# Folding the exponentials' sums of the large attention with accumulating DMAs

### Which function is being tuned?

```python
def pam(x, wq, bq, wk, bk, wv, bv, gamma):
    N, Cc, H, W = x.shape
    L = H * W                                    # 4096
    xf = x.reshape(N, Cc, L)
    q = jnp.einsum('oc,ncl->nlo', wq, xf) + bq
    k = jnp.einsum('oc,ncl->nol', wk, xf) + bk[:, None]
    energy = jnp.einsum('nlo,nom->nlm', q, k)    # N x 4096 x 4096
    attn = jax.nn.softmax(energy, axis=-1)
    v = jnp.einsum('oc,ncl->nol', wv, xf) + bv[:, None]
    out = jnp.einsum('ncm,nlm->ncl', v, attn).reshape(N, Cc, H, W)
    return gamma * out + x
```

### What does the change do?

Groups 0, 3, 4 and 7 now leave two slots and the other four groups one: twelve slots, in three sets of four. After group 4 POOL's queue issues a DMA that adds slots 4 to 7 to slots 0 to 3 in place, after group 7 another that adds slots 8 to 11 (1,048,576 bytes each, on 128 partitions). Before each, POOL waits until the additions that made the slots are done, before the second also for the first DMA to land. TensorE waits for the second DMA and multiplies four slots with `ones` in place of ten. Its order (`PE_STEP1`) is as it was. The four kept slots alternate between two halves of `quads`; the eight others lie in `qall` and are written anew each step, once their fold has landed.

```diff
--- before.py
+++ after.py
@@ -53,10 +53,11 @@
 UNIT_TAPS = (2, 10, 17)
 GROUPS = TILES[1] // GROUP
 
-DUO_GROUPS = (2, 5)
+DUO_GROUPS = (0, 3, 4, 7)
 SLOT = [g + sum(d < g for d in DUO_GROUPS) for g in range(GROUPS)]
 SLOTS = GROUPS + len(DUO_GROUPS)
-SLOT_RING = GROUPS + NCH
+KEPT = 4
+FOLD_AFTER = (4, 7)
 PAIRS = (TILES[0] // 2, TILES[1] // 2)
 PAIRS_ALL = (PAIRS[0] + PAIRS[1]) * NCH
 EXPS = (PAIRS[0], TILES[1])
@@ -320,6 +321,7 @@
         quad_ready = sem("quad_ready")
         odd_duo_ready = sem("odd_duo_ready")
         odd_quad_ready = sem("odd_quad_ready")
+        folded = [sem(f"folded{i}") for i in range(SLOTS // KEPT - 1)]
         ones_done = sem("ones_done")
         norm1_step = sem("norm1_step")
         half0_ready = sem("half0_ready")
@@ -435,14 +437,20 @@
         def slots(c, i, n=1):
 
 
-            i = (c * SLOTS + i) % SLOT_RING
-            return quads[:, i:i + n, :] if i < GROUPS else spill[:, i - GROUPS:i - GROUPS + n, :]
-
-        def slots_free(b, c, g):
-
-
-            i = c * SLOTS + SLOT[g] + (g in DUO_GROUPS) - SLOT_RING
-            return b * NCH + i // SLOTS + 1 + 1 if i >= 0 else 0
+            if i < KEPT:
+                return quads[:, KEPT * (c % 2) + i:KEPT * (c % 2) + i + n, :]
+            return spill[:, i - KEPT:i - KEPT + n, :]
+
+        def slots_free(engine, b, c, g):
+
+
+            if SLOT[g] < KEPT:
+                if c >= 2:
+
+                    engine.wait_ge(ones_done, b * NCH + (c - 2) + 1 + 1)
+            elif c:
+
+                engine.wait_ge(folded[SLOT[g] // KEPT - 1], 16 * (b * NCH + c))
 
         def units_beside(c, t):
 
@@ -593,9 +601,7 @@
                 halves = probs[:, slot:slot + 2, :], probs[:, slot + 2:slot + 4, :]
 
                 pool.wait_ge(exp_done, exp_no(b, 1, c, GROUP * (g + 1) + 2))
-                if slots_free(b, c, g):
-
-                    pool.wait_ge(ones_done, slots_free(b, c, g))
+                slots_free(pool, b, c, g)
                 if g in DUO_GROUPS:
                     nc.gpsimd.tensor_tensor(slots(c, SLOT[g], 2), *halves, ALU.add).then_inc(duo_ready, 1)
                     return
@@ -607,6 +613,26 @@
                 pool.wait_ge(duo_ready, at + 1 + 2)
                 nc.gpsimd.tensor_tensor(slots(c, SLOT[g])[:, 0, :], duos[:, 0, :], duos[:, 1, :],
                                         ALU.add).then_inc(quad_ready, 1)
+
+            def fold_slots(b, c, i):
+
+
+                whole, at = c < NCH - 1, FOLD_AFTER[i]
+                late = at if whole else at - at % 2
+
+                pool.wait_ge(duo_ready, group_no(b, c, late) + 1 + 2)
+
+                pool.wait_ge(quad_ready, quad_no(b, c, late + 1))
+                if not whole:
+
+                    pool.wait_ge(odd_duo_ready, b * (GROUPS // 2) + (at + 1) // 2)
+
+                    pool.wait_ge(odd_quad_ready, b * DVE_QUADS + sum(g not in DUO_GROUPS for g in range(1, at + 1, 2)))
+                if i:
+
+                    pool.wait_ge(folded[i - 1], 16 * (b * NCH + c + 1))
+                nc.gpsimd.dma_start(slots(c, 0, KEPT), slots(c, KEPT * (i + 1), KEPT), accum_op=ALU.add)\
+                    .then_inc(folded[i], 16)
 
             def divide(b, c):
 
@@ -649,6 +675,9 @@
                 for c in range(NCH):
                     for g in range(0, GROUPS, 1 if c < NCH - 1 else 2):
                         quad(b, c, g)
+                        for i in range(len(FOLD_AFTER)):
+                            if (FOLD_AFTER[i] == g if c < NCH - 1 else FOLD_AFTER[i] // 2 == g // 2):
+                                fold_slots(b, c, i)
 
         @block.tensor
         def _(pe):
@@ -815,19 +844,9 @@
             def sum_quads(b, c):
 
 
-                whole = c < NCH - 1
-
-                pe.wait_ge(duo_ready, group_no(b, c, GROUPS - 1 if whole else GROUPS - 2) + 1 + 2)
-
-                pe.wait_ge(quad_ready, quad_no(b, c, GROUPS))
-                if not whole:
-
-                    pe.wait_ge(odd_duo_ready, (b + 1) * (GROUPS // 2))
-
-                    pe.wait_ge(odd_quad_ready, (b + 1) * DVE_QUADS)
-                for g in range(SLOTS):
-                    j = 32 * (g % 4)
-                    last = mm(sum_bank(c)[j:j + 32, :], ones[:, :], slots(c, g)[:, 0, :], start=(g < 4), stop=(g >= SLOTS - 4))
+                pe.wait_ge(folded[-1], 16 * (b * NCH + c + 1))
+                for i in range(KEPT):
+                    last = mm(sum_bank(c)[32 * i:32 * i + 32, :], ones[:, :], slots(c, i)[:, 0, :])
                 last.then_inc(ones_done, 1)
 
             def total(b, c):
@@ -1500,7 +1519,7 @@
                 slot, at = GROUP * (g % 2), b * (GROUPS // 2) + g // 2
                 halves = probs[:, slot:slot + 2, :], probs[:, slot + 2:slot + 4, :]
 
-                dve.wait_ge(ones_done, slots_free(b, NCH - 1, g))
+                slots_free(dve, b, NCH - 1, g)
                 if g in DUO_GROUPS:
                     v.tensor_tensor(slots(NCH - 1, SLOT[g], 2), *halves, ALU.add).then_inc(odd_duo_ready, 1)
                     return
```

### What did one profiled run look like?

How to read it: one execution, slowest core, us unless ns; L and a number is a source line. 1 busy time by engine, 2 the same in 40 slices (tenths; PEclk the granted TensorE clock), 3 DMA queues, 4 the chain that set the end, 5 groups by cost and what they waited for, 6 DMA issues and landing times.

```text
span 892.8 us, 15551 instructions; the slowest of 8 cores (889.5 to 892.8 us)
## 1 busy us (share of the span) xinstructions
PE 839.5 (94%) x6100; PEld 385.5 (43%) x6100; DVE 659.1 (74%) x1190; ACT 529.0 (59%) x880; POOL 527.2 (59%) x321
## 2 busy tenths in 40 slices
PE   5899999899999999989989999998999999999997
PEld 2344465443333333334654445654433333333364
DVE  8678555788898889746676874577888889885542
ACT  6377633366676667664645774344776667667533
POOL 7522333289989999963310323344989898998400
PEclk9699999889999999999998999997999999999998
DMA  5000000000000000000000000000000000000001
GB/s 112 0 1 1 1 24 1 1 1 2 1 1 2 14 1 2 1 1 12 16 20 13 1 1 0 1 1 1 2 1 1 1 2 2 1 1 2 1 12 35
DMA packets 3448, 6.62 MB, mean 7 GB/s; under 512 B 1200, under 2 KB 1456, under 8 KB 3376
## 3 DMA queue, kind: packets, MB, share of 16 engines
q1 hardware_dynamic: 3152, 5.60, 2.7%
q10 hardware_dynamic: 224, 0.04, 0.0%
HBM read 3.54 MB, written 2.10 MB: 6 GB/s over the span
## 4 chain that ended last, share of the span: by engine, by line
PE 74%; DVE 16%; ACT 5%; issue 3%; POOL 1%; DMA 0%; ACTq 0%; DVEq 0%
PE work L656 30%; PE acc L656 28%; PE ring L656 16%; DVE mx L1476 7%; ACT probs L1237 3%; DVE mx L1532 2%; DVE mx_cols L1492 1%; DVE y_pad L1602 1%; DVE c_pad L1605 1%; DVE keys L1747 1%; PE acc L990 1%; DVE pooled L1739 0%; DMA wi<-in_w_in 0%; DVE pooled L1511 0%; ACT coarse L1157 0%
## 5 line engine op out<-in xcount | busy, mean ns | idle before, releaser
L1237 ACT ACTIVATE probs<-work 128x512 f32<-128x512 f32 x512 | 282.3, 596 | 136.8 <-PE work L656 128.4
L656 PE MATMUL acc<-probs,pt_ct 64*64 64x512 f32 x2048 | 291.5, 604 | 12.7 <-ACT probs L1237 11.7
L1476 DVE TENSOR_REDUCE mx<-ring 128x1 f32<-128x512 f32 x368 | 240.2, 680 | 67.1 <-PE ring L656 65.4
L605 POOL TENSOR_TENSOR duos<-probs 128x1024 f32<-128x1024 f32 x90 | 211.9, 2354 | 65.9 <-ACT probs L1237 50.3
L656 PE MATMUL work<-x_in,keys 64*64 64x512 bf16 x1024 | 164.3, 386 | 2.7 <-ACT probs L1237 1.3
L656 PE MATMUL ring<-keys,x_in 64*64 64x512 bf16 (+1 forms) x672 | 135.1, 398 | 2.5 <-DVE keys L1795 1.1
L1476 DVE TENSOR_REDUCE mx<-work 128x1 f32<-128x512 f32 x144 | 97.7, 678 | 14.1 <-PE work L656 13.5
L656 PEld LDWEIGHTS acc<-probs,pt_ct 64*64 64x64 f32 x2048 | 82.3, 133 | 46.8 <-ACT probs L1237 36.8
L656 PEld LDWEIGHTS work<-x_in,keys 64*64 64x64 bf16 x1024 | 58.0, 107 | 101.0 <-ACT probs L1237 47.5
L1532 DVE TENSOR_REDUCE mx<-ring 128x1 f32<-128x512 f32 x116 | 76.3, 687 | 18.2 <-PE ring L656 17.4
L656 PE MATMUL work<-y_pad,w 128*128 128x512 f32 x288 | 85.6, 432 | 2.2 <-DVE y_pad L1585 2.2
(11 more groups left out here) (179 smaller groups left out, 1088.5 us busy)
## 6 DMA issues: line engine op xcount, KB each, us to landing
x_in<-in_x SPq DMA_DIRECT2D x8, 256.0 KB, 4.2
out<-quads SPq DMA_DIRECT2D x16, 128.0 KB, 2.3
pc<-in_w_c SPq DMA_DIRECT2D x1, 576.0 KB, 5.8
pc<-in_w_c2p SPq DMA_DIRECT2D x1, 288.0 KB, 6.0
pc<-in_w_c2c SPq DMA_DIRECT2D x1, 288.0 KB, 6.8
idn<-in_ident SPq DMA_DIRECT2D x1, 64.0 KB, 5.9
wi<-in_w_in ACTq DMA_DIRECT2D x1, 32.0 KB, 4.2
proj_v<-in_w_v SPq DMA_DIRECT2D x2, 16.0 KB, 4.6
```

The lines of the kernel that those rows point to most:

```text
L605: nc.gpsimd.tensor_tensor(duos[:, :, :], *halves, ALU.add).then_inc(duo_ready, 1)
L656: return nc.tensor.matmul(o, a, r, start=start, stop=stop)
L1237: nc.scalar.activation(probs[:, t % 8, :], score_bank(c, t), ACT.Exp).then_inc(exp_done, 1)
L1476: v.tensor_reduce(mx[:, par, lt, kc:kc + 1], bank, AX.X, ALU.max).then_inc(max_done, 1)
```

### How fast was the old version?

| | before |
|---|---|
| median time | 894.93 us |
| profiled execution's own time | 894.6 us |
| span of its slowest core | 892.8 us (889.5 to 892.8 on all cores) |
| TensorE (PE) busy | 94% |
| VectorE (DVE) | 74% |
| ScalarE (ACT) | 59% |
| POOL | 59% |
| chain that ended last | PE 74%, DVE 16%, ACT 5% |

### What was expected?

TensorE was taken to bound the kernel inside the large attention: 895 us, plus 14 waits of 5.5 us (77 us), less 29 us of saved work, is +48 us, so 943 us, range 890 to 1000.

### Did it help?

The kernel now needs 8.8% more time.

The changed kernel takes 974.03 us (median) against 894.94 us before, in the same comparison: a ratio of 1.088, 95% interval 1.087 to 1.090, or +79 us. The profiled execution spans 970.5 us on its slowest core, 77.7 us more than before. Some executions of either kernel are slower because the cores of one die show a lower clock (up to 991.5 us before, 1022.2 us after); ratios are those of the fast ones alone.

A forecast was written before the change was run, and what follows sets the result against it.

The forecast's parts named there:

- The gain: TensorE in the large attention: ten slots to four removes two of three rounds, 1.8 us a step, 29 us over 16 steps.
- POOL comes out even: POOL, each step: two second additions of 1.27 us saved against two DMA issues of about 1 us each.
- Where the wait arises: TensorE's sums, place unchanged: group 7 ends at 265.82, slots wanted at 269.58, slack 3.8 us for the second fold.
- How long the fold takes: Second fold, 1.05 MB: 7.5 us as a plain copy including latency and issue, 8 to 12 us when accumulating.
- How often and how long TensorE waits: TensorE before the sums: 4 to 8 us in each of 14 steps, 5.5 us taken; each image's last step behind a convolution.
- The clock: TensorE behind its waits: the forecast has no clock term, only 77 us of waits less 29, +48 us.
- The way out that did not come: Second fold lands about 4.5 us after group 7: wait 0.7 us, 876 us; faster by over 2% given 0.12.

### Why the direction was right and the clock's part of the loss was missed

**The cause.** The kernel is slower because TensorE, which works in order, stands 64.0 us (16 times, 2.6 to 5.5 us, on the profiled core) waiting for the second accumulating DMA before it multiplies the sums, and then runs at a granted clock of 0.50 for some 3 to 6 us each time. With as many DMAs of the same size issued, but TensorE not waiting for the second of a step, the kernel took 865.6 us in place of 974.0. That it is the wait and neither the bytes nor POOL's issues is shown by that run; that the other grouping of the additions is innocent by the kernel before with the new groups alone and no DMA, 893.4 us.

**The gain (right).** The forecast was 1.8 us a step less work on TensorE, 29 us in all. Without the wait the step fell from 29.15 to 27.45 us and the whole by 29.4 us.

**POOL comes out even (right within a few per cent).** The forecast set two additions saved against two DMA issues of about 1 us in each step. An issue occupies POOL 0.87 us, and POOL is busy 514.2 us against 527.2. Its order still counts a little: POOL is 17% of the chain that ended last, against 1% before, as it goes from the issue of the first fold through groups 5, 6 and 7 with hardly a pause and the second fold waits for the last of them. The slack below is 0.3 us smaller than before, which may be its doing; that was not tried apart.

**Where the wait arises (right).** Forecast: the last group of a step, group 7, is added 3.8 us before TensorE wants the sums, and the fold cannot land in that. In the step read after the change group 7 was done at 275.28 and TensorE at the sums at 278.74, a slack of 3.5 us.

**How long the fold takes (too long).** The forecast guessed 8 to 12 us for an accumulating DMA of 1.05 MB, at least 7.5 us for a copy at 232 GB/s. From the end of group 7 to the sums it is 7.4 us, 7.0 of it from issue to landing (7.0 to 8.5 us over the 16). When the second fold moved only 512 KB it landed in 4.6 us, so each half MB costs 2.4 us, 218 GB/s, over about 2.2 us. The Trainium skill ("DMA: Bandwidth & Descriptors", section on the anatomy of a DMA on the GpSimd path) puts a DMA issued by POOL at 2.0 us plus the bytes at 436 GB/s, an estimate of 4.4 us here: the fixed part agrees with the 2.2 us, the rate measured for this accumulating DMA is half of the page's. The Trainium skill ("Collectives: The Full Stack", section on the bandwidth ceiling) explains the reduce of a ring between cores, at half the rate of a copy, by its two source reads for each chunk; the 218 GB/s agree with that, though no copy of the same tiles ran here beside it.

**How often and how long TensorE waits (wrong, in opposite directions).** The forecast counted 14 waits of 5.5 us, 77 us, and took the last step of each image to be covered by a convolution. There are 16: in those two steps the second fold is issued at 443.43 and 916.67, TensorE comes to the sums at 446.74 and 920.19, only 3.3 and 3.5 us later, and stood 3.8 and 3.6 us behind the convolution too. The others took 2.6 to 5.5 us, 4.0 us in the mean of all, so the sum came to 64 us.

**The clock (missed).** The sum in the forecast was waits less saved work: 77 - 29 = +48 us. With the measured waits it would be 64 - 29 = +35, and +79 was measured. The missing 44 us is TensorE at a lower clock: for the same 5908 instructions it is busy 856.4 us, against 809.6 us where it does not wait, 46.8 us more. In the step from 282.70 to 315.88 this can be added up: 27.45 us of work, 4.0 idle, and 5.3 us at a mean clock of 0.68, which lose 5.3 x 0.32 = 1.7 us, make 33.15; the step took 33.18. When useless products filled the wait, the clock stayed up behind 14 of 16 waits and the time fell from 974.0 to 943.4 us.

Not all of the 46.8 us is the half clock behind a wait. Late in the second attention the profiled core and its die run at 0.81 even between the waits; the other die does not. Its core 4 waits 70.7 us for the fold and is busy 35.8 us longer than the same core without the wait. These two, less the 29 us saved, are +77 us, and its span grew by 77.3 us (890.3 to 967.6). So the half clock cost about 36 us, some 2.2 us for each wait. The 0.81 adds some 11 us of busy time on the profiled core, which then waits 7 us less, and its span is 2.9 us longer. In another execution all eight cores kept a mean clock of 0.92 or more, and it took 973.0 us against 972.3. Core 4's busy times, then its idle time before the products with `ones`, and the number of waits:

```profile
PE 845.4 (87%) x5908; PEld 384.3 (40%) x5908; DVE 657.5 (68%) x1188; ACT 528.4 (55%) x880; POOL 515.5 (53%) x323
```

```profile
  DMA quads<-qall: 70.7, 16
```

The forecast priced the idle time of the bounding engine at its own length and no more, and that is the step that failed: it sized the loss at 48 us where 79 us was measured. The direction and the place were right; that the measured time lies no further from the forecast is in part luck, as the waits were put 6 to 13 us too long in sum while the clock was left out. The Trainium skill ("TensorE: Matmul & The Clock Gate", the section on what is actually happening) says that the array's clock is halved by default and that activity releases it; by that rule an idle stretch costs again behind its end, and the trace agrees: 0.50 behind each of the 16 stretches, and 1.00 behind 14 of the 16 filled ones.

**The way out that did not come (right to call it unlikely).** The forecast said that a landing 4.5 us after group 7 would give 876 us. With the second fold cut to half its bytes it landed 4.6 us from its issue, and the kernel took 911 us: the wait was still 2.1 us in the mean (1.15 to 3.4), and 7 of the 16 waits still brought the half clock.

**Not tried.** The sums, which stand behind nine score tiles of the next step (not eight), were not moved further back in TensorE's order with both folds complete. The run without the wait says that about 29 us would be there to gain if nothing else had to move; this is argued, not shown, as the normalisation, the mix and the shared banks behind the sums would move too.

### What carries over to other kernels?

Work taken off the bounding engine pays only if its replacement is ready when that engine's order asks for it: compare the end of the producer plus the landing of the DMA with the first moment the consumer wants it, and move the consumer when the slack is smaller. When the waiting engine is TensorE, price a stretch of several us at more than its length, since the matmuls behind it can run at half clock; here 71 us of waiting came with 36 us of slower matmuls on a core that the 0.81 clock left alone, and the kernel without the wait was 108 us faster. If a wait cannot be avoided, shorten it before anything else: the last 2.4 us of each landing were worth 63 us here, 38 us in 16 shorter waits and the rest in the clock.

### What did the runs show of the hardware?

- An accumulating DMA within SBUF, 128 partitions x 8 KB, issued by POOL: 7.0 us to landing for 1024 KB in the median (up to 8.5 us), 4.6 us for 512 KB; POOL is occupied for 0.87 us, and the addition behind the issue takes 2.5 to 2.65 us in place of 2.35.
- Behind TensorE's idle stretches of 2.6 to 5.5 us the granted clock went to 0.50, on the profiled core for some 6 us where it was longest (315.88 to 322); behind nine stretches of 1.15 to 2.04 us, in the kernel with half the fold, it stayed at 1.00, but in the kernel with filled waits it fell once behind 1.96 us. The fall does not always stand at the end of the stretch: the sums at 282.70 still took 1.06 us behind 3.96 us of idling, and score products took 0.63 us only from 285.45 on.
- In the second attention of the changed kernel the profiled core, number 2, has stretches at a granted clock of 0.81, and core 4, on the other die, has not: 0.78 and 0.90 as the mean from 823.77 to 858.16 (0.76 to 0.78 on the four cores of the one die, 0.90 on those of the other). The slower core comes to its sums later and idles less, so that its step is only 0.6 us longer (34.39 against 33.82 us). PE's timeline of core 2, then of core 4:

```profile
823.77 1.08 PE L685 MATMUL work<-quads,ones 128*32 128x512 f32 x4 [2.63 <-DMA quads<-qall]
```

```profile
822.16 1.93 PE L685 MATMUL work<-quads,ones 128*32 128x512 f32 x8 [4.02 <-DMA quads<-qall]
...
855.98 1.93 PE L685 MATMUL ring<-quads,ones 128*32 128x512 f32 x8 [4.01 <-DMA quads<-qall]
```
